# Scan with linear memory: the next segment's rounding in four steps, and the local products scaled ahead of q's rotation

**Profile.** One profiled execution on the slowest core, in us unless ns is written; L12 is line 12 of the kernel. 1 busy time (PEld: TensorE's weight loads), 2 busy tenths in 40 slices (PEclk: granted clock), 3 DMA queues, 4 the chain that ended last, 5 costly groups with the idle time before them and its releaser, 6 DMA issues. The chain is left out here.

```text
span 3081.2 us, 120443 instructions
## 1 busy us (share of the span) xinstructions
PE 2654.4 (86%) x48945; PEld 1485.8 (48%) x48945; DVE 2534.7 (82%) x7599; ACT 2066.1 (67%) x4309; POOL 1766.1 (57%) x1988
## 2 busy tenths in 40 slices
PE   5887999999999999872340899999999999999998
PEld 2342333333333333372230566666666666666666
DVE  5688999999998999576706789988988888888987
ACT  5786999999999999720000666766666666676665
POOL 5883222222222222241063788888888888888887
PEclk9997999999999999985655999999999999999999
DMA  4675434444434443093023000000000000000000
GB/s 133 202 245 156 93 88 92 95 108 93 91 92 95 106 94 89 23 311 89 0 44 90 10 11 6 9 11 11 11 11 11 11 11 11 4 11 11 11 8 11
DMA packets 173600, 200.99 MB, mean 65 GB/s; under 512 B 31152, under 2 KB 134512, under 8 KB 172784
## 3 DMA queue, kind: packets, MB, share of 16 engines
q1 hardware_dynamic: 170480, 191.87, 24.0%
q0 software_dynamic: 2560, 1.35, 0.4%
HBM read 125.10 MB, written 67.24 MB: 62 GB/s over the span
## 5 line engine op out<-in xcount | busy, mean ns | idle before, releaser
L851 ACT ACTIVATE at_pA<-at_ps 128x512 f32<-128x512 f32 x1024 | 551.9, 615 | 55.5 <-DVE at_ps L903 48.9
L912 DVE CUSTOM_DVE_ANT_0 at_junk<-at_ps,w_cmask 128x512 f32<-128x512 f32 (+3 forms) x1024 | 463.1, 485 | 100.5 <-PE at_ps L754 92.9
L903 DVE TENSOR_TENSOR at_ps<-at_ps,w_ratio 128x128 f32<-128x128 f32 (+3 forms) x1024 | 450.9, 491 | 2.0 <-PE at_ps L748 0.5
L720 POOL TENSOR_SCALAR_AFFINE_SELECT at_pB<-at_pB 128x128 f32<-128x128 f32 x256 | 74.8, 292 | 637.4 <-ACT at_pB L857 635.1
L857 ACT ACTIVATE at_pB<-at_ps 128x512 f32<-128x512 f32 (+1 forms) x768 | 379.7, 532 | 52.9 <-PE at_ps L761 47.0
L2004 POOL TENSOR_TENSOR sc_rb<-sc_rb,v_sin 128x512 f32<-128x512 f32 x256 | 326.7, 1276 | 53.5 <-DVE sc_ra L2262 53.5
L2040 PE MATMUL sc_ps<-sc_xT,v_wqkv 128*128 128x512 f32 x512 | 293.8, 657 | 3.0 <-PEq L56 1.4
L748 PE MATMUL at_ps<-at_aq,at_ak 72*128 72x512 bf16 x1024 | 277.7, 387 | 0.5 <-DVE at_mx L912 0.2
L761 PE MATMUL at_ps<-at_bq,at_bk 75*128 75x512 bf16 (+3 forms) x1024 | 265.8, 302 | 1.5 <-ACT at_pB L857 0.9
L781 PE MATMUL at_ps<-at_pA,at_v 128*32 128x512 f32 x2048 | 261.3, 605 | 1.2 <-ACT at_oT L840 1.2
L1999 POOL TENSOR_TENSOR sc_sk<-sc_ee,sc_relu 128x512 f32<-128x512 f32 x128 | 167.9, 1312 | 143.5 <-ACT sc_ee L2200 143.5
(11 more groups left out here) (319 smaller groups left out, 6088.8 us busy)
## 6 DMA issues: line engine op xcount, KB each, us to landing
parts_scratch<-fr_parts SPq DMA_DIRECT2D x64, 384.0 KB, 4.1
at_bk<-parts_scratch SPq DMA_DIRECT2D x192, 96.0 KB
at_ak<-parts_scratch SPq DMA_DIRECT2D x192, 96.0 KB
v_scratch<-fr_v SPq DMA_DIRECT2D x32, 352.0 KB, 4.5
at_v<-v_scratch SPq DMA_DIRECT2D x32, 352.0 KB, 3.5
at_bq<-parts_scratch SPq DMA_DIRECT2D x128, 64.0 KB
at_aq<-parts_scratch SPq DMA_DIRECT2D x128, 64.0 KB
on_scratch<-at_on SPq DMA_DIRECT2D x32, 256.0 KB, 2.2
```

The lines of the kernel that those rows point to most:

```text
L851: act.activation(pA[:, n % A_RING, j * S:(j + 1) * S], src, ACT.Exp).then_inc(exped, 1)
L903: dve.tensor_tensor(src[:, 0:wide], src[:, 0:wide], W["ratio"][:, S - wide:S], ALU.mult).then_inc(tilted, 1)
L912: ins = dve.tensor_tensor_reduce(junk[:, P * j * (j + 1) // 2:P * (j + 1) * (j + 2) // 2], src[:, col:col + wide], W["cmask"][:, S - wide: ...
```

**Timings so far.**

| what | value |
|---|---|
| median of 3 runs | 3086.09 us (3084.91 to 3090.39) |
| the profiled execution | 3082.91 us, its span 3081.2 us |
| PE, DVE, ACT, POOL busy over the span | 86%, 82%, 67%, 57% |
| PE, DVE, ACT, POOL busy in 1700 to 3070 us (the scan) | 1273.4, 1213.2, 897.7, 1159.1 us of 1370 |
| granted TensorE clock in that stretch | 0.98 |

**Task.**

```python
def step(carry, inp):
    mem, z = carry
    q_s, k_s, v_s, qn_s, kn_s = inp
    scores = jnp.einsum('bhnd,bhmd->bhnm', q_s, k_s) * SCALE
    scores = jnp.where(mask, scores, -jnp.inf)
    sdpa = jnp.einsum('bhnm,bhmd->bhnd', jax.nn.softmax(scores, axis=-1), v_s)
    sq = elu1(qn_s)
    num = jnp.einsum('bhnk,bhkv->bhnv', sq, mem)
    den = jnp.einsum('bhnk,bhk->bhn', sq, z)[..., None]
    mem_out = num / (den + 1e-06)
    out = beta * mem_out + (1.0 - beta) * sdpa
    sk = elu1(kn_s)
    prev_v = jnp.einsum('bhnk,bhkv->bhnv', sk, mem) / jnp.einsum('bhnk,bhk->bhn', sk, z)[..., None]
    mem = mem + jnp.einsum('bhnk,bhnv->bhkv', sk, v_s - prev_v)
    z = z + sk.sum(axis=2)
    return ((mem, z), out)

def fake_quant_fp8(t):
    amax = jnp.max(jnp.abs(t))
    scale = FP8_E4M3_MAX / jnp.maximum(amax, 1e-12)
    q = (t * scale).astype(jnp.float8_e4m3fn).astype(jnp.float32)
    return q / scale
# L1_ffn: einsum('bsd,od->bso', fake_quant_fp8(x), fake_quant_fp8(weight)) + bias
```

**Change tried.** The four rounding instructions, which stood together in the sixth step of a segment (offset 5), are issued one a step at offsets 4 to 7; TensorE's turning of the rounded tokens and ScalarE's copy of them go from offset 6 to offset 7. On VectorE the rotation of q, `rope(2 * s)`, which stood first in the step, now stands behind the scaling of the local products.

```diff
--- before.py
+++ after.py
@@ -1874,6 +1874,19 @@
             wait_h(pool, j)
             pool.tensor_tensor(hb[:, j % 2], ht[:, j % 2], V["bias"][:].unsqueeze(1).broadcast_to([P, BG, D]), ALU.add).then_inc(G["hb_d"], 1)
 
+        def round_piece(dve, link, n, k):
+            v, m = flat(tq[:]), flat(mq[:])
+            if k == 0:
+                wait(dve, "tq_d", n)
+                link(dve.tensor_scalar(m.bitcast(I32), v.bitcast(I32), 0x7F800000, None, ALU.bitwise_and))
+            elif k == 1:
+                link(dve.tensor_scalar(m, m, Q_LEAST, Q_ROUND, ALU.max, ALU.mult))
+            elif k == 2:
+                link(dve.tensor_tensor(v, v, m, ALU.add))
+            else:
+                wait(dve, "xqt", n - 1)
+                dve.tensor_tensor(flat(xq[:]), v, m, ALU.subtract).then_inc(G["xq_d"], 1)
+
         def round_fp8(dve, link, n):
             wait(dve, "tq_d", n)
             wait(dve, "xqt", n - 1)
@@ -1936,6 +1949,7 @@
 
         PT = PER * PAIRS
         STEPS = PT + 6
+        ROUND, TURN_Q = 4, 7
         inside = lambda p: 0 <= p < PT
         starts = range(0, PT, PAIRS)
 
@@ -1960,7 +1974,7 @@
                     user(("k", s), "rp", 2 * s + 2)
                 for j in at_step(s, 5):
                     user(("x", j), "xt_c", j)
-                for j in at_step(s, 6):
+                for j in at_step(s, TURN_Q):
                     user(("xq", j), "xqt_c", j)
                 if s - 13 in starts:
                     user(("y", (s - 13) // PAIRS), "ydone", (s - 13) // PAIRS + 1)
@@ -2278,8 +2292,6 @@
                         dve.tensor_tensor(m, m, ps[:, 2 + 2 * k:4 + 2 * k, 0:BG * VE].rearrange("p b (g v) -> p b g v", g=BG), ALU.add).then_inc(G["mu"], 1)
 
                     for s in range(STEPS):
-                        if s < PT:
-                            rope(2 * s)
                         p = s - 3
                         if inside(p):
                             wait(dve, "pvd", p + 1)
@@ -2292,6 +2304,8 @@
                                                                bc(head(sm[:, p % 4])[:, hh], DH), ALU.mult, ALU.mult)
                             ins.then_inc(G["old"], 1)
                         if s < PT:
+                            rope(2 * s)
+                        if s < PT:
                             sigma_q(s)
                         p = s - 2
                         if inside(p):
@@ -2309,8 +2323,9 @@
                             moments(dve, link, j)
                         for j in at_step(s, 2):
                             shifts(dve, j)
-                        for j in at_step(s, 5):
-                            round_fp8(dve, link, j)
+                        for k in range(4):
+                            for j in at_step(s, ROUND + k):
+                                round_piece(dve, link, j, k)
                         p = s - 2
                         if inside(p):
                             wait(dve, "qr_s", p + 1)
```

**Predicted.** In the scan TensorE was taken as nearly full, waiting on VectorE at two hand-overs a step. Order 40 plus spread 20 less bank wait 5 gives 55 us off 3086, 3031 us; predicted 3030, range 2995 to 3064.

**Effect.** Run time went down by 2.4%.

The changed kernel takes 3014.7 us (median of 4 runs, 3011.12 to 3016.54) against 3088.24 us for the kernel before: a ratio of 0.9756, 95% interval 0.9743 to 0.9769, so 73.5 us less, 71 to 79 us by the interval. The profiled execution has a span of 3011.5 us against 3081.2.

What follows compares the result with a forecast made beforehand.

Steps and rivals of the forecast that it cites:

- The order: Scan, turning of the keys: with the scaling ahead of q's rotation, TensorE's 39.8 us of waiting go, counted as 40 us.
- The spread: Rounding steps, ahead of the memory update's matmuls: 44 us of TensorE idleness, 1.6 us a segment still paid, 20 us gained.
- The later turn of the rounded tokens: Beside the feed-forward matmuls: the next q waits for its bank's copy, 0.3 us a segment, 5 us lost.
- The way to the slower side: VectorE idles ahead of the local products, its later work slips 0.3 us a step, long pieces cost: about 3095 us; slower 0.05.
- 128 steps of about 9.9 us: The scan, where the change was said to act: its number of steps and the length of each.

**Why the prediction was right, and where its sum was wrong.**

The main cause of the measured 73.5 us is the rounding's spread. With four rounding instructions in one step VectorE made TensorE wait some 3 us in each of 15 segments, and behind 13 of these waits TensorE ran for a while at half clock. With the rounding left out of the old kernel altogether it took 3029.29 instead of 3091.85 us: that block cost 62.6 us. With it spread and nothing else changed but the turn that follows it, the kernel took 3045.4 instead of 3090.4 us: 45 us off. The order of q's rotation and the scaling brought the rest.

- *Direction and range: right.* 3030 us with 2995 to 3064 was forecast, 3014.7 came. The sum of its terms was 55 us, 73.5 came. The order was put too high (40 us for some 25 to 31), the spread with its lost bank too low (15 us for 45). That the two misses had opposite signs and brought the sum this near is luck.

- *The order: put first, the scaling ends well ahead of TensorE's turning of the keys, and the 39.8 us that TensorE waited for it go, counted as 40 us. The mechanism is right, the size too high.* The wait fell to 0.5 us with the order changed alone. The kernel gained 21 us by that (3090.4 to 3069.0), about 18 us where both kernels have no rounding, the turn of the rounded tokens moved as well, and 31 us where the pieces are already spread (3045.4 to 3014.7). A wait that is removed counts only as far as the next one lies behind it. With the order alone 11.6 us of it reappeared ahead of the memory update, in the step in which VectorE sets the time. With the pieces spread 34.8 us of it went and TensorE's idle time in the scan fell by 23 us (59.4 to 36.2), as small waits ahead of the recalls, the scores and the update grew by some 11. The plain step now takes 9.56 us with TensorE full, 0.27 us less than before.

- *The spread: each piece meets about 0.98 us of VectorE's slack, the long ones overrun it, 1.6 us a segment is still paid, and 20 us come in all. This is the step that failed.* Two terms were missed or mis-sized. First, what is still paid: 24 us were set aside. In the changed kernel 3 us were measured by the medians (3014.7 against 3011.4 without any rounding), 6 by the ratios to the kernel before, 8 by the length of the scan in one trace of each. With q's rotation still in front, it was 16 us (3045.4 against 3029.3), and 6.0 of these are TensorE's wait for the bank behind the moved turn. The slack was read at one place, the 0.98 us in which VectorE waits for what TensorE reads from the memory for q. It fits that, once the scaling comes first, VectorE can be late in the rest of the step too before TensorE has to wait; no run shows this by itself. The lengths of the pieces moved too: together they took 4.3 us a segment in the block, 3.5 in the changed kernel (the last one 0.68 us by its median instead of 1.64, but the third 1.11 instead of 0.69), and 4.5 when spread with q's rotation still in front.

- *The spread again: the clock was left out.* Behind the 2.95 us of idleness the memory update's matmuls took 1.30 instead of 0.92 us and the tokens' turn 1.11 instead of 0.66, at a granted clock of 0.50 to 0.56. With two spare matmuls in the idle time and VectorE's work unchanged the kernel was 15.5 us faster. The forecast took the wait's own 44 us as the whole cost of the block; 44 and 15.5 make 60, close to the 62.6 measured. The step with the rounding shows the same two parts: 15.11 us before, 14.09 with the idle time filled, 11.09 with no rounding, so 1.0 us a segment for the clock and 3.0 for the wait. The row with 1.30 us stood among those it was read from, without a plain step's 0.92 beside it.

- *The later turn of the rounded tokens: the next q waits for the copy of its PSUM bank, 5 us lost. About right.* 7.1 us of that wait stand in the changed kernel's trace, in 14 segments.

- *The way to the slower side, VectorE idling ahead of the local products and late ever after, did not come.* VectorE does wait for the local products, 17.4 us in 30 steps, but TensorE's wait ahead of the memory update is 8.7 us all the same, where it was 45.3; and the pieces do not cost in four steps what they cost in one. The 3095 us given for this way are not the sum of its terms: 3086 less 40, with 0.3 us in 128 steps and the bank's 5 us added, is about 3090.

- *"128 steps of about 9.9 us."* That is the plain step; the mean over a segment was 10.7 us (85.91 in 8 steps). No term hangs on it.

What stays open: how far the pieces and the order help each other. The times say 31 us for the order with the pieces and 21 without; the length of the scan in one trace each says 25 and 20, as 6 of the 31 us lie ahead of the scan, where the two programs are the same. What is left fits the wait ahead of the update, which grew by 11.6 us where the order met the whole block and by 3.1 where it met the pieces.

**What to carry to other kernels.**

A block of work that was done once in a segment, 4.3 us on an engine with about a microsecond of slack a step, cost 4.2 us each time (62.6 us in 15); cut into pieces of a step each it cost next to nothing here once the order left room for them (3 to 8 us in all), and some 10 us with the old order, the moved turn's 6 not counted. When a wait of a few microseconds ahead of TensorE is read off, read the length of the first matmuls behind it as well, against the same matmuls in a plain step: the wait costs more than its own length if the clock fell. And a wait that is removed is worth what the next limit leaves of it, a half to three quarters here; look up in the same step which engine would be full without it.

**What the runs showed of the hardware that was not expected.**

Idleness of 2.95 us inside a busy stretch was enough for TensorE's clock to be halved (0.50), and keeping TensorE busy with matmuls whose results nobody reads made the kernel 15.5 us faster. It does not happen every time, and not only by the length of the wait. In the kernel before one such wait of 2.97 us had full clock behind it, and with the order changed alone one of 3.15 us, as the timelines show by the update's 0.91 and 0.92 us. Of the 15 updates behind the rounding waits 5 ran at full speed (0.91 or 0.92 us) in the kernel before, and 10 with the order alone, though the waits ahead of these 10 were 3.0 to 3.3 us long and those of before 2.8 to 3.2:

```profile
2347.79 0.91 PE L2067 MATMUL sc_ps<-v_uu,sc_skN 32*64 32x65 f32 x64 [2.97 <-DVE sc_t L2321]
```

```profile
2255.79 0.92 PE L2067 MATMUL sc_ps<-v_uu,sc_skN 32*64 32x65 f32 x64 [3.15 <-DVE sc_t L2321]
```

An instruction of VectorE that only reads and writes SBUF has no fixed length here: the last rounding piece has these durations (least, median, greatest, in ns), first in the changed kernel, then with the pieces alone, where GpSimd's instructions lie otherwise against it:

```profile
L1888 DVE TENSOR_TENSOR sc_xq<-sc_tq,sc_mq x15: 679/681/1779, 1766.6 to 2900.5; 128x512 bf16<-128x512 f32 x15
```

```profile
L1888 DVE TENSOR_TENSOR sc_xq<-sc_tq,sc_mq x15: 926/1702/1725, 1771.8 to 2929.5; 128x512 bf16<-128x512 f32 x15
```

Where it takes 0.68 us, the GpSimd instruction beside it is the long one, 1.75 us instead of about 1.27:

```profile
2170.92 0.68 DVE L1888 TENSOR_TENSOR sc_xq<-sc_tq,sc_mq 128x512 bf16<-128x512 f32 x1
2170.98 1.75 POOL L2021 TENSOR_TENSOR sc_qr<-sc_ra,sc_rb 128x512 f32<-128x512 f32 x1
```

VectorE's started 0.06 us earlier, and GpSimd's is longer by 0.48 us. With the pieces alone it is the other way round:

```profile
1853.84 1.27 POOL L2021 TENSOR_TENSOR sc_qr<-sc_ra,sc_rb 128x512 f32<-128x512 f32 x1
1853.94 1.72 DVE L1888 TENSOR_TENSOR sc_xq<-sc_tq,sc_mq 128x512 bf16<-128x512 f32 x1
```

All 30 last pieces of the two traces fall into these two cases. In 12 VectorE starts first, by 0.04 to 0.07 us: it takes 0.68 us and GpSimd 1.75 to 1.77. In 18 GpSimd starts first, by 0.04 to 0.89 us: it takes 1.27 or 1.28 us, and VectorE takes 0.93 to 1.78 us, always so that it ends 0.55 us behind GpSimd's end. The Trainium skill, page "SBUF — State Buffer", section "SBUF: two separate sides", has the two engines share a pair of ports that is locked for a whole instruction, and names VectorE operations with two SBUF inputs among those that need it. By that rule the one that starts second waits, and the traces agree in all 30. That the ports are the cause no run here isolates.
